# Up projection of a mixture-of-experts kernel in units of 512 tokens instead of 256

## The chip, the cores and the metric

The kernel runs on one core of a Trainium2 chip. The metric is the device time of one execution in microseconds (us), from runs of the whole program; a profiled execution gives the spans and waits below. Engines are named as in the profile: PE is TensorE (PEld its weight loads, PEldq its sequencer), DVE is VectorE, ACT is ScalarE, POOL is GpSimd, and SP issues plain DMAs.

## What is computed

For x of shape (8, 1024, 256), in float32, with D = 256, FF = 512, 16 experts, the two best per token, and a capacity of 1280 rows per expert (8192 tokens x 2 / 16 x 1.25):

```
x = x + 0.5 * ffn(layernorm(x))
x = x + attention(layernorm(x))          # one causal head, 256 wide, per batch row
x = x + 0.5 * ffn(layernorm(x))

ffn:  probs = sigmoid(x @ gate_w.T);  top_vals, sel = top_k(probs, 2);  weights = top_vals / sum
      each expert takes its first 1280 picks, in token order:  padded[e, c, :]
      h = gelu(padded[e] @ w1[e])        # 256 -> 512, the up projection
      y = h @ w2[e]                      # 512 -> 256, the down projection
      out[token] = sum over its two picks of weight * y
```

## The kernel before

Four phases follow one another: routing of the first ffn, its expert stage (`m1`), attention together with the routing of the second ffn, and the second expert stage (`m2`). Both expert stages come from one function, `expert_phase`. In the first, rows are fetched by gathers of POOL (L867) and results stored by SP (L826); in the second, rows are fetched by plain DMAs of SP (L815) and results added to the output by indirect DMAs of POOL (L877, the scatter).

An expert's 1280 rows are ten tiles of 128 and are worked on as five groups of 256 (`GRP = 2` tiles, `GT = 256`, `GPE = 5`). One turn of the loop (`body`) does a pair of experts, ten groups j = 0 to 9 (`PAIR`); there are eight pairs (`NPAIR`), the first and the last written out and the six between in a hardware loop. Where an expert was chosen by fewer tokens, its fifth group has one tile or none: `where_taken` (L923 to L939) branches on the count, read into a register at L1018 at the start of each `body`, between the full form, a one-tile form and `none`, which issues only a tiny matmul (`small`, L941) to keep the semaphores counting.

A group passes these steps. PE transposes its rows into a PSUM bank `px` (`turn`, four transposes, L952). Products are done in float32r with a split into a high and a low part, three products for one: ACT copies the bank to `xh` (L1036), DVE subtracts to get `xl` (L1077). PE multiplies up (`mm_up`, L977): four blocks of FF, each two blocks of D times three pairs of operands, 24 matmuls with 256 moving columns each. ACT applies gelu to two blocks at a time (`gelu`, L1044), DVE splits the result into `hh` (L1087) and `hl` (L1089). PE multiplies down (`mm_down`, L1004): here the hidden values are the 128-wide weight blocks and w2 is the moving operand with 256 columns, 24 matmuls a group. ACT copies or weights the result (`weight`, L1054 in the first stage, L1059 in the second).

The order is written by hand. Each engine runs, for each j, the turning step of group j + 2, the up step of group j + 1 and the down step of group j (`ahead(i, j, 2, ...)`, `ahead(i, j, 1, ...)`):

```
turn(0, 0)
turn(0, 1)
mm_up(0, 0)
in_turn(pe, 0, end, body)
...
    ahead(i, j, 2, turn)
    ahead(i, j, 1, mm_up)
    mm_down(i, j)
```

`x`, `h` and their splits have two buffers each, chosen by j % 2; gathered rows have ten (`NXG`), fetched seven groups ahead (`AHEAD`), results five (`NYO`). The up projection has two PSUM regions of two banks, the down projection two banks. DVE also splits the next expert's weights, one of four parts after each of the groups 1 to 4. Ahead of the second stage SP issues the rows of groups 0 and 1, then 1 MB of weights for the second expert, then the rows of groups 2 to 6; in the first stage it issues that load once group 1 is gathered.

## Time and profile before

| | |
|---|---|
| time, median of 3 runs | 1708.35 us (1708.25 to 1708.77) |
| the profiled execution's own time | 1707.72 us |
| its span, first to last instruction | 1706.0 us |
| mean granted TensorE clock | 0.95 of full speed |
| PE busy / weight loads | 1462.6 us (86%) / 1381.0 us (81%) |
| DVE, ACT, POOL busy | 1089.8 (64%), 690.2 (40%), 836.8 us (49%) |
| HBM traffic over the span | 136 GB/s |

The span is cut into phases by what runs: routing to about 169 us, the first expert stage to 616, attention to 1250, the second expert stage to the end. Busy times are sums of durations of one engine without overlap counted twice; a busy PE is not a PE at its peak. The time from the start of one matmul to the start of the next, the step, is what a stream of matmuls takes; a matmul's own duration includes filling and draining and overlaps the next.

### The profile page before, as it was taken

To read this page: it belongs to the slowest core of one execution; us is meant where nothing else is said; L and a number is where in the kernel's file an instruction comes from. 1 tells how busy PE (TensorE), PEld (TensorE's weight loads), DVE (VectorE), ACT (ScalarE), POOL (GpSimd) and SP (SyncE) were. 2 spreads that over 40 slices of the span, in tenths; PEclk is the share of its full clock that TensorE was granted. 3 is DMA by queue.
4 is the path that set the end of the run, shared out by engine and by line. 5 is a ranking of instruction groups with operands and counts; after the bars stand their busy time and mean duration, and the time that the engine had idled before them with its cause. 6 is when DMAs were issued, how large, how long until landed. Compare 5 with 4: busy or idle time off the path is not lost. (4 is left out here: it accounts for less than half of the span.)

```text
span 1706.0 us, 32392 instructions
## 1 busy us (share of the span) xinstructions
PE 1462.6 (86%) x10972; PEld 1381.0 (81%) x10973; DVE 1089.8 (64%) x2829; ACT 690.2 (40%) x1348; POOL 836.8 (49%) x809
## 2 busy tenths in 40 slices
PE   5896899999999946899797797979259999999996
PEld 4674899999999945788686686868259999999995
DVE  4998656666676635777575575755246666776763
ACT  3431334443444414455344353434124444454442
POOL 2434733343344133544655747434726555676665
PEclk9999999999999977999898898989579999999998
DMA  4440656566566443343442334412257676777753
GB/s 151 147 131 25 199 178 191 178 194 200 162 214 190 140 162 98 124 131 109 139 137 92 130 107 148 127 44 90 94 154 149 127 148 122 154 132 159 158 92 44
DMA packets 186175, 233.33 MB, mean 137 GB/s; under 512 B 15328, under 2 KB 164320, under 8 KB 186080
## 3 DMA queue, kind: packets, MB, share of 16 engines
q1 hardware_dynamic: 143072, 154.44, 28.7%
q0 software_dynamic: 43008, 77.63, 20.6%
q8 instruction: 58, 0.95, 0.2%
q14 instruction: 37, 0.30, 0.1%
HBM read 121.00 MB, written 111.02 MB: 136 GB/s over the span
## 5 line engine op out<-in xcount | busy, mean ns | idle before, releaser
L877 POOL DMA_INDIRECT out<-m_yo,m_xg x160 | 262.3, 1639 | 194.4 <-ACT m_yo L1059 126.7
L1004 PE MATMUL psum<-m_w2h,m_hh 128*128 128x256 f32 x1092 | 310.9, 285 | 0.0
L1004 PE MATMUL psum<-m_w2l,m_hh 128*128 128x256 f32 x1092 | 308.9, 283 | 0.0
L1004 PE MATMUL psum<-m_w2h,m_hl 128*128 128x256 f32 x1092 | 308.9, 283 | 0.0
L867 POOL DMA_INDIRECT m_xg<-rows,m_gidx x160 | 166.4, 1040 | 223.4 <-ACT m_yo L1054 191.3
L1044 ACT ACTIVATE m_h<-psum 128x512 f32<-128x512 f32 x320 | 189.1, 600 | 192.0 <-PE psum L977 189.9
L1077 DVE TENSOR_TENSOR m_xl<-psum,m_xh 128x512 fp32r<-128x512 f32 x160 | 110.3, 689 | 198.2 <-ACT m_xh L1036 197.9
L977 PE MATMUL psum<-m_xh,m_w1h 128*128 128x256 f32 (+1 forms) x1112 | 235.6, 293 | 0.6 <-DVE m_xl L1077 0.6
L1089 DVE TENSOR_TENSOR m_hl<-m_h,m_hh 128x512 fp32r<-128x512 f32 x320 | 222.7, 696 | 11.0
L977 PE MATMUL psum<-m_xl,m_w1h 128*128 128x256 f32 (+1 forms) x1112 | 224.7, 284 | 0.0
L977 PE MATMUL psum<-m_xh,m_w1l 128*128 128x256 f32 (+1 forms) x1112 | 224.5, 284 | 0.0
L1004 PEld LDWEIGHTS psum<-m_w2l,m_hh 128*128 128x128 f32 x1092 | 209.5, 192 | 0.0
L1004 PEld LDWEIGHTS psum<-m_w2h,m_hl 128*128 128x128 f32 x1092 | 209.5, 192 | 0.0
L1004 PEld LDWEIGHTS psum<-m_w2h,m_hh 128*128 128x128 f32 x1092 | 209.4, 192 | 0.0
L1087 DVE CAST m_hh<-m_h 128x512 fp32r<-128x512 f32 x320 | 142.0, 444 | 96.1 <-ACT m_h L1044 95.1
L1305 POOL DMA_INDIRECT at_yb<-y,pick_slot x128 | 125.3, 979 | 149.0 <-DVE at_xa L1566 58.8
L977 PEld LDWEIGHTS psum<-m_xh,m_w1l 128*128 128x128 f32 x1112 | 174.1, 193 | 0.0
L977 PEld LDWEIGHTS psum<-m_xh,m_w1h 128*128 128x128 f32 x1112 | 173.3, 193 | 1.0 <-DVE m_xl L1077 1.0
L977 PEld LDWEIGHTS psum<-m_xl,m_w1h 128*128 128x128 f32 x1112 | 173.8, 192 | 0.0
L483 POOL DMA_INDIRECT rows<-at_route_xn,at_route_to_slot x128 | 125.5, 981 | 41.6 <-issue 38.0
L952 PE MATMUL psum<-ident,m_xg 128*128 128x128 f32 x546 | 85.1, 279 | 56.4 <-DMA m_xg<-rows 38.0
L1036 ACT ACTIVATE m_xh<-psum 128x512 fp32r<-128x512 f32 x160 | 95.4, 596 | 82.6 <-PE psum L952 82.3
(210 smaller groups left out, 3029.4 us busy)
## 6 DMA issues: line engine op xcount, KB each, us to landing
rows<-m_empty SPq DMA_DIRECT2D x16, 1440.0 KB
m_xg<-rows SPq DMA_DIRECT2D x80, 288.0 KB, 3.3
y<-m_yo SPq DMA_DIRECT2D x80, 256.0 KB, 2.3
raw<-w SPq DMA_DIRECT2D x32, 512.0 KB, 5.1
m_raw<-w SPq DMA_DIRECT2D x32, 512.0 KB, 5.2
r_xc<-x SPq DMA_DIRECT2D x16, 512.0 KB, 4.2
rows<-r_xn SPq DMA_DIRECT2D x8, 1024.0 KB, 7.2
at_xa<-x SPq DMA_DIRECT2D x16, 512.0 KB, 5.2
```

The costliest lines, as they stand in the source:

```text
L483: pool.indirect_dma_start(self.rows[:, :], bass.IndirectOffsetOnAxis(self.to_slot[:, g:g + 1], axis=0), self.xn_of(c)[:, j, :], None,).the ...
L867: pool.indirect_dma_start(xg[b][:, t, :], None, rows[:, :], bass.IndirectOffsetOnAxis(gidx[j // GPE][:, k:k + 1], axis=0),).then_inc(gathe ...
L877: pool.indirect_dma_start(stream[:, :], bass.IndirectOffsetOnAxis(xg[j % NXG][:, t, TOKEN:TOKEN + 1].bitcast(U32), axis=0), yo[b][:, t, :] ...
L952: last = pe.transpose(px[j % 2][:, k * P:(k + 1) * P], xg[b][:, t, d * P:(d + 1) * P], s.ident[:])
L977: last = pe.matmul(out, a[w][:, d, f * P:(f + 1) * P], b[p][:, d, 0:n_rows], start=(n == 0), stop=(n == 3 * DC - 1))
L1004: last = pe.matmul(out, a[p][:, f, t * P:(t + 1) * P], b[w][:, f, :], start=(n == 0), stop=(n == 3 * FC - 1))
L1036: act.activation(xh[j % 2][:], px[j % 2].rearrange("p (d t) -> p d t", d=DC), ACT.Copy).then_inc(x_hi, 1)
L1044: act.activation(h[p][:, 2 * q:2 * q + 2, :], ph[p][:, q * BANK:(q + 1) * BANK].rearrange("p (f t) -> p f t", f=2), ACT.Gelu).then_inc(act ...
L1077: dve.tensor_tensor(xl[j % 2][:].rearrange("p d t -> p (d t)"), px[j % 2], xh[j % 2][:].bitcast(F32).rearrange("p d t -> p (d t)"), ALU.su ...
L1087: dve.tensor_copy(hh[p][:, rows, :], h[p][:, rows, :]).then_inc(h_hi, 1)
L1089: dve.tensor_tensor(hl[p][:, rows, :], h[p][:, rows, :], hh[p][:, rows, :].bitcast(F32), ALU.subtract).then_inc(h_lo, 1)
L1305: pool.indirect_dma_start(yb[g % NYB][:], None, s.y1[:, :], bass.IndirectOffsetOnAxis(s.pick_slot[:, at:at + 1], axis=0),).then_inc(y_in[g ...
```

## The change

The up projection works on units: groups 0 and 1 of an expert joined, groups 2 and 3 joined, group 4 alone (`UNIT_GROUPS = (2, 2, 1)`), six units a pair of experts. A joined unit has 512 moving columns a matmul, so 24 matmuls serve two groups. `xh`, `xl`, `h`, `hh` and `hl` are twice as wide and chosen by unit; each of the four PSUM banks of the up projection holds one 128-row block of FF for 512 tokens (or two blocks for 256 in the single unit). Gelu and the split of h work on parts of 512 values a partition as before: four parts in a joined unit, two in the single one (`UNIT_PARTS`). The pipeline of every engine steps by units: turn unit u + 2, up unit u + 1, then down the groups of unit u one after another. The down projection, the fetching of rows, the stores, scatters and weight loads keep their size. The four parts of the weight split come two after unit 0 and two after unit 1.

```diff
+QT = 2 * GT
+UNIT_GROUPS = (2, 2, 1)
+UNIT_PARTS = (4, 4, 2)
+UPE = len(UNIT_GROUPS)
+UNITS = 2 * UPE
+PARTS = 2 * sum(UNIT_PARTS)
...
-        xh = [sb(f"xh{i}", [P, DC, GT], F32R) for i in range(2)]
-        xl = [sb(f"xl{i}", [P, DC, GT], F32R) for i in range(2)]
-        h = [sb(f"h{i}", [P, FC, GT], F32) for i in range(2)]
-        hh = [sb(f"hh{i}", [P, FC, GT], F32R) for i in range(2)]
-        hl = [sb(f"hl{i}", [P, FC, GT], F32R) for i in range(2)]
+        xh = [sb(f"xh{i}", [P, DC, QT], F32R) for i in range(2)]
+        xl = [sb(f"xl{i}", [P, DC, QT], F32R) for i in range(2)]
+        h = [sb(f"h{i}", [P, FC, QT], F32) for i in range(2)]
+        hh = [sb(f"hh{i}", [P, FC, QT], F32R) for i in range(2)]
+        hl = [sb(f"hl{i}", [P, FC, QT], F32R) for i in range(2)]
...
-        ph = [psum[:, (2 + 2 * i) * BANK:(4 + 2 * i) * BANK] for i in (0, 1)]
+        ph = [psum[:, (2 + q) * BANK:(3 + q) * BANK] for q in range(4)]
...
+        def bank_read(eng, i, u, q):
+
+            before = first_part(u - 1) + q if UNIT_PARTS[(u - 1) % UPE] > q else first_part(u - 2) + q
+            after(eng, act_h, i * PARTS + before + 1)
 
...
-                def mm_up(i, j):
+                def mm_up(i, u):
+
+                    last_group = groups_of(u)[-1]
 
                     def some(tiles):
-                        p, w, n_rows = j % 2, j // GPE, tiles * P
-                        pe.wait_ge(x_lo, i * PAIR + j + 1)
-                        if j % GPE == 0:
+                        p, w = u % 2, u // UPE
+                        quad = UNIT_GROUPS[u % UPE] == 2
+                        n_rows = QT if quad else tiles * P
+                        pe.wait_ge(x_lo, i * PAIR + last_group + 1)
+                        if u % UPE == 0:
                             pe.wait_ge(w_split, (i * 2 + w) * 4 + 2)
                         for f in range(FC):
-                            if f % 2 == 0:
-                                after(pe, act_h, (i * PAIR + j - 2) * 2 + f // 2 + 1)
-                            out = ph[p][:, f * GT:f * GT + n_rows]
+                            q = f if quad else f // 2
+                            if quad or f % 2 == 0:
+                                bank_read(pe, i, u, q)
+                            at = 0 if quad else f % 2 * GT
+                            out = ph[q][:, at:at + n_rows]
...
-                            if f % 2:
+                            if quad or f % 2:
                                 last.then_inc(up, 1)
 
                     def none():
-                        pe.wait_ge(x_lo, i * PAIR + j + 1)
+                        pe.wait_ge(x_lo, i * PAIR + last_group + 1)
                         for q in range(2):
-                            pe.wait_ge(act_h, (i * PAIR + j - 2) * 2 + q + 1)
-                            small(ph[j % 2][:, q * BANK:(q + 1) * BANK], up)
-
-                    where_taken(j, some, none)
+                            bank_read(pe, i, u, q)
+                            small(ph[q], up)
+
+                    where_taken(last_group, some, none)
 
                 def mm_down(i, j):
 
                     def some(tiles):
-                        p, w = j % 2, j // GPE
-                        pe.wait_ge(h_lo, (i * PAIR + j + 1) * 2)
+                        u, w = unit_of(j), j // GPE
+                        p, at = u % 2, columns(j).start
+                        pe.wait_ge(h_lo, i * PARTS + first_part(u + 1))
                         after(pe, weighted, (i * PAIR + j - 1) * GRP)
                         if j % GPE == 0:
                             pe.wait_ge(w_split, (i * 2 + w) * 4 + 4)
                         for t in range(tiles):
...
                     for w in range(2):
                         chosen_by[w] = pe.value_load(s.chosen_by[0:1, bass.ds(i * 2 + w, 1)], min_val=0,
                                                      max_val=T * TOPK)
-                    for j in range(PAIR):
-                        ahead(i, j, 2, turn)
-                        ahead(i, j, 1, mm_up)
-                        mm_down(i, j)
+                    for u in range(UNITS):
+                        ahead(i, u, 2, turn_unit, UNITS)
+                        ahead(i, u, 1, mm_up, UNITS)
+                        for j in groups_of(u):
+                            mm_down(i, j)
+
+                def turn_unit(i, u):
+                    for j in groups_of(u):
+                        turn(i, j)
 
                 chosen_by = [None, None]
-                turn(0, 0)
-                turn(0, 1)
+                turn_unit(0, 0)
+                turn_unit(0, 1)
                 mm_up(0, 0)
                 in_turn(pe, 0, end, body)
 
...
             def _(act):
                 def x_high(i, j):
                     act.wait_ge(turned, i * PAIR + j + 1)
-                    after(act, up, (i * PAIR + j - 1) * 2)
-                    act.activation(xh[j % 2][:], px[j % 2].rearrange("p (d t) -> p d t", d=DC),
+                    u = unit_of(j)
+                    after(act, up, i * PARTS + first_part(u - 1))
+                    act.activation(xh[u % 2][:, :, columns(j)], px[j % 2].rearrange("p (d t) -> p d t", d=DC),
                                    ACT.Copy).then_inc(x_hi, 1)
 
-                def gelu(i, j):
-                    p = j % 2
-                    for q in range(2):
-                        act.wait_ge(up, (i * PAIR + j) * 2 + q + 1)
-                        after(act, h_lo, (i * PAIR + j - 2) * 2 + q + 1)
-                        act.activation(h[p][:, 2 * q:2 * q + 2, :],
-                                       ph[p][:, q * BANK:(q + 1) * BANK].rearrange("p (f t) -> p f t", f=2),
-                                       ACT.Gelu).then_inc(act_h, 1)
+                def x_high_unit(i, u):
+                    for j in groups_of(u):
+                        x_high(i, j)
+
+                def gelu(i, u):
+                    after(act, h_lo, i * PARTS + first_part(u - 1))
+                    for q in range(UNIT_PARTS[u % UPE]):
+                        act.wait_ge(up, i * PARTS + first_part(u) + q + 1)
+                        act.activation(part_of(h, u, q), part_of_bank(u, q), ACT.Gelu).then_inc(act_h, 1)
 
...
                 def body(i):
-                    for j in range(PAIR):
-                        ahead(i, j, 2, x_high)
-                        ahead(i, j, 1, gelu)
-                        weight(i, j)
-
-                x_high(0, 0)
-                x_high(0, 1)
+                    for u in range(UNITS):
+                        ahead(i, u, 2, x_high_unit, UNITS)
+                        ahead(i, u, 1, gelu, UNITS)
+                        for j in groups_of(u):
+                            weight(i, j)
+
+                x_high_unit(0, 0)
+                x_high_unit(0, 1)
                 gelu(0, 0)
                 in_turn(act, 0, end, body)
 
             @block.vector
             def _(dve):
                 def x_low(i, j):
+                    p = unit_of(j) % 2
                     dve.wait_ge(x_hi, i * PAIR + j + 1)
-                    dve.tensor_tensor(xl[j % 2][:].rearrange("p d t -> p (d t)"), px[j % 2],
-                                      xh[j % 2][:].bitcast(F32).rearrange("p d t -> p (d t)"),
-                                      ALU.subtract).then_inc(x_lo, 1)
-
-                def split_h(i, j):
-                    p = j % 2
-                    after(dve, down, i * PAIR + j - 1)
-                    for q in range(2):
-                        rows = slice(2 * q, 2 * q + 2)
-                        dve.wait_ge(act_h, (i * PAIR + j) * 2 + q + 1)
-                        dve.tensor_copy(hh[p][:, rows, :], h[p][:, rows, :]).then_inc(h_hi, 1)
-                        dve.wait_ge(h_hi, (i * PAIR + j) * 2 + q + 1)
-                        dve.tensor_tensor(hl[p][:, rows, :], h[p][:, rows, :], hh[p][:, rows, :].bitcast(F32),
+                    dve.tensor_tensor(xl[p][:, :, columns(j)], px[j % 2].rearrange("p (d t) -> p d t", d=DC),
+                                      xh[p][:, :, columns(j)].bitcast(F32), ALU.subtract).then_inc(x_lo, 1)
+
+                def x_low_unit(i, u):
+                    for j in groups_of(u):
+                        x_low(i, j)
+
+                def split_h(i, u):
+                    after(dve, down, i * PAIR + first_group(u - 1))
+                    for q in range(UNIT_PARTS[u % UPE]):
+                        n = i * PARTS + first_part(u) + q + 1
+                        dve.wait_ge(act_h, n)
+                        dve.tensor_copy(part_of(hh, u, q), part_of(h, u, q)).then_inc(h_hi, 1)
+                        dve.wait_ge(h_hi, n)
+                        dve.tensor_tensor(part_of(hl, u, q), part_of(h, u, q), part_of(hh, u, q).bitcast(F32),
                                           ALU.subtract).then_inc(h_lo, 1)
 
...
                 def body(i):
-                    for j in range(PAIR):
-                        ahead(i, j, 2, x_low)
-                        ahead(i, j, 1, split_h)
-                        part = j % GPE - 1
-                        if part >= 0 and j < GPE:
-                            split_w(i, 1, part)
-                        elif part >= 0 and i is not end:
-                            split_w(i + 1, 0, part)
+                    for u in range(UNITS):
+                        ahead(i, u, 2, x_low_unit, UNITS)
+                        ahead(i, u, 1, split_h, UNITS)
+                        for part in ((0, 1), (2, 3), ())[u % UPE]:
+                            if u < UPE:
+                                split_w(i, 1, part)
+                            elif i is not end:
+                                split_w(i + 1, 0, part)
 
                 for part in range(4):
                     split_w(0, 0, part)
-                x_low(0, 0)
-                x_low(0, 1)
+                x_low_unit(0, 0)
+                x_low_unit(0, 1)
                 split_h(0, 0)
```

What stands in a row on PE shows the two places that matter most. The names are those of the code: `ident` and `m_xg` for the transposes of gathered rows, `m_xh` and `m_xl` with `m_w1h` and `m_w1l` for the up projection.

PE before, the first rows of the first expert stage:

```order
L644 UNCONDITIONAL_BRANCH
L923 UNCONDITIONAL_BRANCH
L952 MATMUL psum<-ident,m_xg 128x128 x8
L977 MATMUL psum<-m_xh,m_w1h 128x256 x2
L977 MATMUL psum<-m_xl,m_w1h 128x256 x2
L977 MATMUL psum<-m_xh,m_w1l 128x256 x2
```

PE after the change, the same place:

```order
L650 UNCONDITIONAL_BRANCH
L965 UNCONDITIONAL_BRANCH
L994 MATMUL psum<-ident,m_xg 128x128 x16
L1025 MATMUL psum<-m_xh,m_w1h 128x512 x2
L1025 MATMUL psum<-m_xl,m_w1h 128x512 x2
L1025 MATMUL psum<-m_xh,m_w1l 128x512 x2
```

Sixteen transposes, of four groups, now stand ahead of the first product, where eight stood; the products are twice as wide.

PE before, from the last down projection of a pair of experts (its empty form) over the loop's jump to the next pair:

```order
L941 MATMUL psum<-ident_bf,ones_bf 128x16
L936 UNCONDITIONAL_BRANCH
L75 REGISTER_ALU
L75 COMPARE_AND_BRANCH
L1018 TENSOR_LOAD chosen_by
L1018 ISA x2
L1018 TENSOR_LOAD chosen_by
L1018 ISA x2
L952 MATMUL psum<-ident,m_xg 128x128 x4
L977 MATMUL psum<-m_xh,m_w1h 128x256 x2
```

PE after the change, the same place:

```order
L1067 TENSOR_LOAD chosen_by
L1067 ISA x2
L1067 TENSOR_LOAD chosen_by
L1067 ISA x2
L973 COMPARE_AND_BRANCH
L994 MATMUL psum<-ident,m_xg 128x128 x4
L973 UNCONDITIONAL_BRANCH
L976 COMPARE_AND_BRANCH
```

The first turn of a pair was that of group 2, without a condition; now it is that of unit 2, the fifth group, and two branches stand before the next up projection.

## Rows read from the trace of the kernel before

**Rows 1.** Windows: busy us (and instructions) per engine, clock, DMA, from 300 to 400.
```profile
300.00:400.00 100.00, 99.95 (x845) 99.50 (x843) 67.19 (x109) 42.01 (x75) 38.99 (x41) 1.00 0.62 192
```

**Rows 2.** Chain that ended last, pieces: start us, us, what; one group.
```profile
1655.44 0.44 PE psum L952 x4
1655.88 2.88 PE psum L977 x24
```

**Rows 3.** Groups by shape: busy us, mean ns, idle before.
```profile
L1004 PE MATMUL psum<-m_w2h,m_hh 128*128 128x256 f32 x1092 | 310.9, 285 | 0.0
...
L977 PE MATMUL psum<-m_xh,m_w1h 128*128 128x256 f32 x1072 | 227.7, 294 | 0.6 <-DVE m_xl L1077 0.6
```

**Rows 4.** Timeline of PE, attention's q and k projection: start us, us, what.
```profile
713.36 0.48 PE L1363 MATMUL psum<-at_xTh,at_wh 128*128 128x512 f32 x1
...
714.60 0.39 PE L1363 MATMUL psum<-at_xTh,at_wl 128*128 128x512 f32 x1
...
724.12 0.40 PE L1363 MATMUL psum<-at_xTh,at_wl 128*128 128x512 f32 x1
```

**Rows 5.** Timeline of PE, up projection just behind transposes.
```profile
1261.05 0.48 PE L977 MATMUL psum<-m_xh,m_w1h 128*128 128x256 f32 x2
1261.37 0.40 PE L977 MATMUL psum<-m_xl,m_w1h 128*128 128x256 f32 x2
```

**Rows 6.** Timeline of PE, attention's scores; four steps between these.
```profile
951.37 0.40 PE L1363 MATMUL psum<-at_qkh,at_qkl 128*128 128x512 f32 x1
...
952.30 0.33 PE L1363 MATMUL psum<-at_qkh 128*128 128x384 f32 x1
```

**Rows 7.** Waits of PE, 190 to 620 and 1262 to 1690: total us, times, longest.
```profile
PE psum L952 <- issue: 4.6, 3, 1.6
...
PE psum L952 <- issue: 2.2, 3, 0.9
```

**Rows 8.** Branch on PE's sequencer (ns, first and last start), and timeline of PE.
```profile
L931 PEldq COMPARE_BRANCH  x1: 208/208/208, 397.9 to 397.9; - x1
...
400.08 0.18 PE L941 MATMUL psum<-ident_bf,ones_bf 128*128 128x16 bf16 x1
401.87 0.43 PE L952 MATMUL psum<-ident,m_xg 128*128 128x128 f32 x2 [1.60 <-issue]
```

**Rows 9.** Start of the first expert stage; landing is that of the 179.91 gather.
```profile
177.76 1.11 PE L952 MATMUL psum<-ident,m_xg 128*128 128x128 f32 x4 [1.47 <-DMA m_xg<-rows,m_gidx]
178.53 0.78 PE L977 MATMUL psum<-m_xh,m_w1h 128*128 128x256 f32 x2
179.91 0.95 POOL L867 DMA_INDIRECT m_xg<-rows,m_gidx  x1 [0.30 <-issue]
...
DMA to landing us min/median/max: 5.1/5.1/5.1
```

**Rows 10.** Start of the second; landings are those of the two issues from 1252.55.
```profile
1256.02 0.80 PE L977 MATMUL psum<-m_xh,m_w1h 128*128 128x256 f32 x2 [0.56 <-DVE m_xl L1077]
...
1252.55 1.02 SPq L815 DMA_DIRECT2D m_xg<-rows  x2
...
DMA to landing us min/median/max: 7.1/7.2/7.3
```

**Rows 11.** Timeline of ACT and POOL at the kernel's end, groups 7 to 9.
```profile
1686.12 0.84 ACT L1059 ACTIVATE m_yo<-psum,m_xg 128x256 f32<-128x256 f32 x2 [2.28 <-PE psum L1004]
...
1687.76 1.65 POOL L877 DMA_INDIRECT out<-m_yo,m_xg  x1 [2.44 <-ACT m_yo L1059]
...
1697.17 1.55 POOL L877 DMA_INDIRECT out<-m_yo,m_xg  x1 [0.30 <-issue]
```

**Rows 12.** Costliest groups of the page: busy us, mean ns, idle before.
```profile
L1044 ACT ACTIVATE m_h<-psum 128x512 f32<-128x512 f32 x320 | 189.1, 600 | 192.0 <-PE psum L977 189.9
...
L1089 DVE TENSOR_TENSOR m_hl<-m_h,m_hh 128x512 fp32r<-128x512 f32 x320 | 222.7, 696 | 11.0
...
L1087 DVE CAST m_hh<-m_h 128x512 fp32r<-128x512 f32 x320 | 142.0, 444 | 96.1 <-ACT m_h L1044 95.1
```

More of the change, by code:

```diff
@@ L789, in expert_phase, with ahead, first_group, first_part @@
         px = [psum[:, i * BANK:(i + 1) * BANK] for i in (0, 1)]
-        ph = [psum[:, (2 + 2 * i) * BANK:(4 + 2 * i) * BANK] for i in (0, 1)]
+        ph = [psum[:, (2 + q) * BANK:(3 + q) * BANK] for q in range(4)]
         po = [psum[:, i * BANK:(i + 1) * BANK] for i in (6, 7)]
         end = NPAIR - 1
-        def ahead(i, j, n, part):
-            if j + n < PAIR:
+        def ahead(i, j, n, part, of=PAIR):
+            if j + n < of:
                 part(i, j + n)
             elif i is not end:
-                part(i + 1, j + n - PAIR)
+                part(i + 1, j + n - of)
+        def first_group(u):
+            return u // UPE * GPE + sum(UNIT_GROUPS[:u % UPE])
+        def first_part(u):
+            return u // UPE * sum(UNIT_PARTS) + sum(UNIT_PARTS[:u % UPE])
+        def groups_of(u):
+            return range(first_group(u), first_group(u) + UNIT_GROUPS[u % UPE])
+        def unit_of(j):
+            return [u for u in range(UNITS) if j in groups_of(u)][0]
+        def columns(j):
+            k = j - first_group(unit_of(j))
+            return slice(k * GT, (k + 1) * GT)
+        def part_of(buf, u, q):
+            if UNIT_GROUPS[u % UPE] == 2:
+                return buf[u % 2][:, q, :]
+            return buf[u % 2][:, 2 * q:2 * q + 2, 0:GT]
+        def part_of_bank(u, q):
+            return ph[q] if UNIT_GROUPS[u % UPE] == 2 else ph[q].rearrange("p (f t) -> p f t", f=2)
+        def bank_read(eng, i, u, q):
+            before = first_part(u - 1) + q if UNIT_PARTS[(u - 1) % UPE] > q else first_part(u - 2) + q
+            after(eng, act_h, i * PARTS + before + 1)
         with nc.Block() as block:
@@ L999, in some @@
                         for t in range(tiles):
-                            out = po[p][:, t * D:(t + 1) * D]
+                            out = po[j % 2][:, t * D:(t + 1) * D]
                             n = 0
@@ L1003, in some @@
                                 for a, b in ((hh, w2h), (hh, w2l), (hl, w2h)):
-                                    last = pe.matmul(out, a[p][:, f, t * P:(t + 1) * P], b[w][:, f, :],
+                                    last = pe.matmul(out, a[p][:, f, at + t * P:at + (t + 1) * P], b[w][:, f, :],
                                                      start=(n == 0), stop=(n == 3 * FC - 1))
@@ L1009, in none @@
                     def none():
-                        pe.wait_ge(h_lo, (i * PAIR + j + 1) * 2)
+                        pe.wait_ge(h_lo, i * PARTS + first_part(unit_of(j) + 1))
                         pe.wait_ge(weighted, (i * PAIR + j - 1) * GRP)
```

## The prediction

> **What bounds the kernel now.** I read the windows of busy time first, then the groups by shape, then the chain and PE's waits. Inside an expert stage TensorE (PE) is practically always busy: 99.95 of the 100 us from 300 to 400, with VectorE (DVE) at 67 and ScalarE (ACT) at 42 [rows 1]. So in both expert stages every nanosecond of PE's stream counts, and other engines count only where PE must wait for them. The chain shows one group as PE sees it: 0.44 us for four transposes, then 24 matmuls of the up projection in 2.88 us, that is 0.120 us a step [rows 2]; the down projection has the same 24 steps of 0.120. The steps, not the durations, are the price: the matmuls overlap, so their mean duration of 0.28 to 0.29 us [rows 3] says nothing on throughput.
>
> How much work is there? The 256-wide form of the up projection has 1072 records for each of its three operand pairs, 3216 in all [rows 3]. Four groups of each of 16 experts in two stages are 128 groups x 24 = 3072; the other 144 are 6 fifth groups. The down projection has 3 x 1092 = 3276 = 3072 + 6 x 24 + 5 x 12: five more fifth groups had one tile, and 32 - 11 = 21 were empty. Hence 64 joined pairs of groups are certain, and the fifth unit is mostly nothing on PE.
>
> **Term 1, the joined products.** Removed: 64 x 48 = 3072 matmuls of 256 columns, and as many weight loads. Added: 64 x 24 = 1536 of 512 columns with the same weights. Removed time: 64 x 48 x 0.120 = 368.6 us. What a 512-wide step costs is in the attention stage: the q and k projection has the same form, a 128x128 float32r weight block and a moving operand of 512 contiguous columns, with DVE and ACT busy beside it. A burst of 48 starts at 713.36, its sixth matmul at 714.60 and its 48th at 724.12 [rows 4]: 42 steps in 9.52 us, 0.2267 each, against 0.240 for two of 256. Both fit "columns at 2.4 GHz plus 0.0133": 0.1067 + 0.0133 and 0.2133 + 0.0133. The first five steps took 1.24 instead of 1.13; but the first product after transposes is 0.08 late at 256 columns also (two steps in 0.32 instead of 0.24 [rows 5]), so I charge 0.03 a burst. A joined burst is 24 x 0.2267 + 0.03 = 5.47 us against 5.76: **-18.6 us** in 64. Bounds: 64 x (5.76 - 5.44) = 20.4 saved at best; the attention scores, also 512 wide, step by 0.93/4 = 0.2325 [rows 6], and at that rate 64 x (5.73 - 5.58) = 9.6 is saved. I take the projection, because its operands and its uninterrupted bursts are those of the changed code.
>
> The Trainium skill (TensorE: Matmul & The Clock Gate, "Back-to-back issue gap") puts a warm back-to-back gap at columns over 2.4 GHz plus about 2.5 ns. By it joining saves 2.5 ns a pair, 1536 x 0.0025 = 3.8 us, less the 1.9 for the bursts' starts, and the sum below would be +5.7. The trace differs: its fixed part is 13.3 ns at both widths [rows 2, 4].
>
> **Term 2, the loop's end.** Where the last fifth group of a pair of experts is empty, PE idles between the small matmul of its down projection and the next transposes: 4.6 us in three places in the first stage, 2.2 in three in the second [rows 7]. PE's queue does the branches, the loop jump and two register loads there. It reaches the first branch at 397.9 and the next transposes start at 401.87 [rows 8]: 3.9 us of sequencing, while the products issued before it last only until 400.08. 17 of them were still to come when it started ((400.08 - 397.9)/0.120, about 18). With joined products the same number ahead is 17 x 0.227 = 3.9 us, which covers it. But the first turn of an iteration is now that of a fifth group with its own branches (0.2 each, estimated from the branch's 208 ns in [rows 8]), so I leave 0.65 us at three places of the first stage and nothing in the second, where the idle is shorter: 6.8 - 2.0 = **-4.8**. Bounds: 0 and -6.8.
>
> **Term 3, the first stage's start.** Now two units, four groups, must be turned before the first product. Before, the first product stood behind two turns and began at 178.53. The last gather of the fourth group starts at 179.91 and lands 5.1 us later, at 185.0 [rows 9]; its turn at the slow rate of the start takes about 0.8 (177.76 to 178.53), so the first product starts at 185.8. That is 7.3 later, less two turns of 0.44 now done: **+6.4**. What runs beside these gathers is a load of 1 MB of weights that SP issues once group 1 is in; were the landing as fast as that of the earlier groups (2.8 us), it would be 4.1. That slow rate (0.193 a transpose, against 0.11 later) hits the first products before and after alike; up to 1.3 more if it lasts longer, since PE now stands still more between the turns.
>
> **Term 4, the second stage's start.** The first product began at 1256.02. The rows of groups 2 and 3 are issued at 1252.55 and half a microsecond later, behind 1 MB of weights, and land after 7.1 to 7.3 [rows 10]: 1259.65 and 1260.35. Two turns at the slow rate (0.8 each) end at 1261.3: 5.3 later, less 0.87: **+4.4**, between 3.5 and 5.5.
>
> **Term 5, the end.** The kernel ends on GpSimd (POOL) adding rows to the output. The scatter of group 7 of the last pair starts 1.64 after its down projection is through (1686.12 to 1687.76), and six transfers follow at 1.88 apart to the last at 1697.17 [rows 11]. After the change, groups 5, 6, 7 and 8 come 2.9 apart instead of 6.2, faster than the 3.76 that POOL needs for one, so the queue runs full from group 5. From the end of group 8's down projection: before 11.3 + 1.6 - 2.9 = 10.0, now 10 transfers, 18.8 + 1.6 - 8.8 = 11.6: **+1.6**, between 0 and 3. In the first stage plain stores on SP take this place, one issue a group, so I add nothing there.
>
> **What costs nothing, and its cover.** ACT and DVE do the same work in the same shapes (gelu 0.60, cast 0.44, subtraction 0.70, each of 128x512 [rows 12]), on other slices. The tightest point is the empty fifth unit: PE's cycle of it is two turns and one burst, 0.87 + 5.47. The down projection of the next unit needs the last gelu and split of that burst, 0.6 + 1.14 and about as much queued, some 2 to 3 us after the burst, and PE has the next burst, 5.47 us, in between; margin 3 us. DVE has a third of its time free [rows 1], and the splits of weights are kept out of the cycle of the fifth unit. Gathers run seven groups ahead and the turn now up to four groups ahead instead of two; the row buffer still comes free some four groups, 24 us, before it is read. Loads, stores and scatters keep their number and order on SP and POOL.
>
> **Sum:** -18.6 - 4.8 + 6.4 + 4.4 + 1.6 = -11.0 us. Against the profiled execution's 1707.7 us that is 1696.7; the median of the runs lies 0.6 above, so I say **1697.3**.
>
> **The rivals.** (A) *A joined product costs by the column, and the width saves little* (the slower end). For it: the scores' 0.2325, with single steps of 0.236; what could do it is a product that waits for the next weight block rather than for its own columns. Against it: 42 even steps of 0.2267. With a step g the sum is -64 x (5.73 - 24g) - 4.8 + 12.4. It is zero at g = 0.234; at 0.240, two old steps, it is +9.5 and 1718; at 0.2325 it is -2.0 and 1706. The rule of the page quoted above is a case of this rival, with a third of its chance. (B) *A new wait at unit boundaries*: DVE or ACT comes too late in the short cycle of the empty fifth unit. Each 0.35 us in 32 experts takes the 11 us away; 0.2 would give 1704. For it: units are coarser, and nothing in this trace ran so. Against: the margins above. (C) *The starts are cheap*: landings at 2.8 us and no longer stretch at the slow rate, all boundary idle gone and 20.4 saved: -20.4 - 6.8 + 4.1 + 3.5 = -19.6, 1689.
>
> **How the numbers follow.** The measurement can tell 0.2%, 3.4 us. Forecast with its sizes (-18 to -4): 0.64. C: 0.10. A: 0.15, of which a third slower, a third within, a third still a small gain. B: 0.11, half of it slower, half within. Faster by over 0.2%: 0.64 + 0.10 + 0.05 = 0.79; within: 0.05 + 0.05 = 0.11; slower: 0.10. The range goes from C's 1689 to 1706, where A stands at the scores' rate.
>
> **What would show it.** Right: 1536 up matmuls of 128x512 with steps of 0.227; chain pieces of 24 in 5.4 to 5.5 us; PE's idle on "issue" before the transposes near 2 us; first products near 185.8 and, counted from the stage's start, 5.3 later in the second stage; scatters without gap from group 5 of the last pair. Wrong: steps of 0.233 or more (A), PE waiting for m_hl or m_xl inside a stage (B), or PE waiting for gathers after the start, which I have priced at nothing.

## Result and profile after

The changed kernel takes 1696.26 us (median, 1695.03 to 1700.07); the kernel before, run beside it, 1708.3. The ratio is 0.9934, with a 95% interval from 0.9916 to 0.9951: 11.3 us faster by the ratio, 12.0 by the two medians. The profiled execution took 1695.37 us, over a span of 1693.6.

First the window in the middle of the first expert stage (us, then busy us and instructions of PE, PEld, DVE, ACT, POOL, then clock, DMA share, GB/s):

```profile
300.00:400.00 100.00, 99.35 (x684) 91.62 (x683) 68.18 (x110) 41.54 (x74) 39.48 (x41) 1.00 0.59 184
```

PE still bounds the stage [rows 1]. It is busy as long as before, with 684 matmuls instead of 845. Next, from the costliest groups of the page (busy us, mean ns, idle before):

```profile
L1025 PE MATMUL psum<-m_xh,m_w1h 128*128 128x512 f32 (+2 forms) x600 | 183.1, 386 | 0.4
...
L1147 DVE CAST m_hh<-m_h 128x512 fp32r<-128x512 f32 x320 | 143.1, 447 | 69.0 <-ACT m_h L1102 66.4
```

The up projection has 3 x 600 matmuls, 1536 of them 512 wide; ACT and DVE do what they did [rows 12]. What a step gained is read from the chain of waits (start us, us, what): one expert with an empty fifth group, after the change.

```profile
1543.56 0.87 PE psum L994 x8
1544.43 5.47 PE psum L1025 x24
1549.90 0.05 PE psum L983 x2
1549.95 5.54 PE psum L1025 x24
1555.50 5.75 PE psum L1053 x48
1561.25 0.87 PE psum L994 x8
1562.12 0.03 PE psum L983 x2
1562.16 5.86 PE psum L1053 x48
1568.01 0.87 PE psum L994 x8
```

The cycle from 1543.56 to 1568.01 is 24.45 us long: 16 transposes, 48 joined products, 96 down products. The same expert cycle before:

```profile
1498.74 0.44 PE psum L952 x4
...
1523.82 0.44 PE psum L952 x4
```

That is 25.08 us, without an idle piece in it. The joined form saves 0.63 an expert, 0.315 a pair of groups.

The first stage's start after the change, timeline of PE (start us, us, what, idle before):

```profile
174.77 1.11 PE L994 MATMUL psum<-ident,m_xg 128*128 128x128 f32 x4 [9.70 <-DMA m_xg<-rows,m_gidx]
...
182.04 1.12 PE L994 MATMUL psum<-ident,m_xg 128*128 128x128 f32 x4 [3.60 <-DMA m_xg<-rows,m_gidx]
184.13 1.12 PE L994 MATMUL psum<-ident,m_xg 128*128 128x128 f32 x4 [0.97 <-DMA m_xg<-rows,m_gidx]
184.90 1.20 PE L1025 MATMUL psum<-m_xh,m_w1h 128*128 128x512 f32 x2
```

The first product stands at 184.90 instead of 178.53 [rows 9]; PE waits 3.60 for the third group's rows and 0.97 for the fourth's. The second stage's start:

```profile
1245.13 1.12 PE L994 MATMUL psum<-ident,m_xg 128*128 128x128 f32 x4 [37.92 <-DMA m_xg<-rows]
...
1252.14 1.97 PE L994 MATMUL psum<-ident,m_xg 128*128 128x128 f32 x8 [4.47 <-DMA m_xg<-rows]
1253.76 1.20 PE L1025 MATMUL psum<-m_xh,m_w1h 128*128 128x512 f32 x2
```

PE's waits inside the stages, 190 to 616 and 1240 to 1690 (total us, times, longest):

```profile
PE psum L983 <- issue: 0.9, 2, 0.6
...
PE psum L983 <- issue: 1.7, 3, 0.8
```

Beside these the list has only the waits for rows at the second start; no wait for `m_hl` or `m_xl` is left. The idle that the list names at the loop's jump is 2.6 us in five places where it was 6.8 in six [rows 7]. Last the tail, timeline of POOL:

```profile
1668.07 1.55 POOL L919 DMA_INDIRECT out<-m_yo,m_xg  x1 [5.16 <-ACT m_yo L1115]
...
1684.82 1.55 POOL L919 DMA_INDIRECT out<-m_yo,m_xg  x1 [0.30 <-issue]
```

Ten scatters follow one another at 1.86 us.

Where the time went, cut at PE's first transpose of a stage and its last small product of the last fifth group (us, from the two timelines):

| | to first stage | first stage | attention | second stage | rest of the span |
|---|---|---|---|---|---|
| before | 175.2 | 439.9 | 638.5 | 436.4 | 16.1 |
| after | 174.8 | 433.0 | 637.4 | 429.8 | 18.7 |
| difference | -0.4 | -6.9 | -1.1 | -6.7 | +2.6 |

The two stages gave 13.5 us, the tail took 2.6 back, and 1.5 lie in phases that the change doesn't touch.

### The profile page after: what moved, and what is told of

It is laid out like the page before. It is cut to its first block and busy times, and to the rows that moved or that the text cites. A ratio compares the mean times of both kernels' runs of the same rounds, so it can differ in the third digit from the quotient of the medians.

```text
span 1693.6 us, 28886 instructions
## 1 busy us (share of the span) xinstructions
PE 1439.0 (85%) x9436; PEld 1292.6 (76%) x9437; DVE 1090.6 (64%) x2829; ACT 689.7 (41%) x1348; POOL 841.5 (50%) x809
## 5 line engine op out<-in xcount | busy, mean ns | idle before, releaser
L919 POOL DMA_INDIRECT out<-m_yo,m_xg x160 | 269.0, 1681 | 183.6 <-ACT m_yo L1115 111.8
L1102 ACT ACTIVATE m_h<-psum 128x512 f32<-128x512 f32 x320 | 189.8, 602 | 186.3 <-PE psum L1025 185.8
L1135 DVE TENSOR_TENSOR m_xl<-psum,m_xh 128x512 fp32r<-128x512 f32 x160 | 104.9, 687 | 204.6 <-ACT m_xh L1091 203.9
L1025 PE MATMUL psum<-m_xh,m_w1h 128*128 128x512 f32 (+2 forms) x600 | 183.1, 386 | 0.4
L1025 PE MATMUL psum<-m_xl,m_w1h 128*128 128x512 f32 (+2 forms) x600 | 176.6, 376 | 0.0
L1025 PE MATMUL psum<-m_xh,m_w1l 128*128 128x512 f32 (+2 forms) x600 | 176.1, 375 | 0.0
L1423 PE MATMUL psum<-at_vh,at_pTh 128*128 128x256 f32 x288 | 87.0, 302 | 49.4 <-DVE at_route_xc L1697 49.4
L1025 PEld LDWEIGHTS psum<-m_xl,m_w1h 128*128 128x128 f32 x600 | 110.4, 189 | 20.8
L994 PE MATMUL psum<-ident,m_xg 128*128 128x128 f32 x546 | 76.6, 282 | 58.4 <-DMA m_xg<-rows 42.7
L1025 PEld LDWEIGHTS psum<-m_xh,m_w1l 128*128 128x128 f32 x600 | 110.2, 189 | 21.0
L1091 ACT ACTIVATE m_xh<-psum 128x512 fp32r<-128x512 f32 x160 | 89.2, 602 | 90.2 <-PE psum L994 89.8
```

The costliest lines, as they stand in the source:

```text
L919: pool.indirect_dma_start(stream[:, :], bass.IndirectOffsetOnAxis(xg[j % NXG][:, t, TOKEN:TOKEN + 1].bitcast(U32), axis=0), yo[b][:, t, :] ...
L994: last = pe.transpose(px[j % 2][:, k * P:(k + 1) * P], xg[b][:, t, d * P:(d + 1) * P], s.ident[:])
L1025: last = pe.matmul(out, a[w][:, d, f * P:(f + 1) * P], b[p][:, d, 0:n_rows], start=(n == 0), stop=(n == 3 * DC - 1))
L1091: act.activation(xh[u % 2][:, :, columns(j)], px[j % 2].rearrange("p (d t) -> p d t", d=DC), ACT.Copy).then_inc(x_hi, 1)
L1102: act.activation(part_of(h, u, q), part_of_bank(u, q), ACT.Gelu).then_inc(act_h, 1)
L1135: dve.tensor_tensor(xl[p][:, :, columns(j)], px[j % 2].rearrange("p (d t) -> p d t", d=DC), xh[p][:, :, columns(j)].bitcast(F32), ALU.subt ...
```

## Experiments

All start from the changed kernel, and each was timed beside the kernel before. Since attention differs by itself (last experiment), an edit is judged by the duration of the stage in its profile, cut as above, and only then by the median. Changed kernel: stages 433.0 and 429.8.

### e1_halves: the products 256 wide again, the units kept

```diff
-                            n = 0
-                            for a, b in ((w1h, xh), (w1h, xl), (w1l, xh)):
...
-                                    last = pe.matmul(out, a[w][:, d, f * P:(f + 1) * P], b[p][:, d, 0:n_rows],
+                            for c in range(0, n_rows, GT):
+                                e = min(c + GT, n_rows)
+                                n = 0
+                                for a, b in ((w1h, xh), (w1h, xl), (w1l, xh)):
...
+                                        last = pe.matmul(out[:, c:e], a[w][:, d, f * P:(f + 1) * P], b[p][:, d, c:e],
```

> The unit pipeline stays, but each up product of a joined unit is issued as two of 256 columns (first group, then second, in the same bank). Theory (the gain is the fixed 13.3 ns a matmul): bursts of 48 in 5.76 us instead of 24 in 5.47, +18.6 us, and the queue holds only 17 x 0.120 us ahead at the loop's end again, +2 to +5: about 1717 to 1720 us, 9 to 12 above the kernel before. Rival (the regrouping of the pipeline, fewer changes between products and transposes, is what gained): 1696 to 1700.

Measured: 1724.10 us (1722.91 to 1725.28), ratio to before 1.0088 [1.0074, 1.0102]; 27.8 above the changed kernel, where at most 24 were expected. The first stage takes 446.5 and the second 443.2, 13.5 and 13.4 more than after the change. The expert cycle, in the chain of waits:

```profile
1510.57 0.87 PE psum L994 x8
...
1518.20 5.74 PE psum L1027 x48
...
1535.61 0.87 PE psum L994 x8
```

The cycle is 25.04 us, 0.59 above 24.45, which is 18.9 us in 32 experts: the width by itself carries the whole of the gain in the cycle (0.63), and the regrouping almost none. The rest of the excess is at the loop's jump. Waits of PE, 190 to 625 and 1260 to 1710:

```profile
PE psum L983 <- issue: 3.2, 5, 1.1
PE psum L994 <- issue: 1.4, 2, 0.9
...
PE psum L983 <- issue: 4.7, 6, 1.1
```

9.3 us in all against 2.6. Wide products thus cover the jump, as they would if PE's sequencer runs a fixed number of matmuls ahead. With narrow ones the new order of units is worse at the jump than the old one was (6.8). The likely reason is that a turn with branches now comes first; no run separates it.

### e2_first_burst_early and e7: the first burst ahead of the second unit's turns

```diff
                 turn_unit(0, 0)
-                turn_unit(0, 1)
                 mm_up(0, 0)
+                turn_unit(0, 1)
```

with the same exchange for ACT and DVE.

> The first unit is multiplied before the second unit is turned, on PE, ACT and DVE. Theory (starts cost 6.4 + 4.4 because the first product waits behind four landings): the first products come at about 178.1 and 1247.9 instead of 184.9 and 1253.8, and PE then waits 1 to 2 us for x_low of unit 1 in each stage: 8 to 9 us less than the changed kernel, 1687 to 1689. Rival (the starts cost little, since the time is given back by later work): within 2 us of the changed kernel.

Measured: 1703.06 (1700.84 to 1706.93), ratio 0.9970 [0.9960, 0.9981]. The expectation failed by 14 us: the stages take 436.6 and 430.9, longer than after the change. The first burst did start early, at 179.97, but PE then ran dry. Timeline of all engines behind it:

```profile
189.00 2.39 POOL L956 MEMSET m_empty<- 128x2720 f32 x1
...
189.14 2.70 DVE L1147 CAST m_hh<-m_h 128x512 fp32r<-128x512 f32 x1 [0.22 <-ACT m_h L1102]
```

and of PE alone:

```profile
193.31 0.17 PE L983 MATMUL psum<-ident_bf,ones_bf 128*128 128x16 bf16 x1 [3.96 <-DVE m_xl L1135]
193.81 1.22 PE L1025 MATMUL psum<-m_xh,m_w1h 128*128 128x512 f32 x2 [0.33 <-DVE m_xl L1135]
194.83 1.05 PE L1025 MATMUL psum<-m_xl,m_w1h 128*128 128x512 f32 x2
195.68 0.63 PE L1025 MATMUL psum<-m_xh,m_w1l 128*128 128x512 f32 x1
```

Two things add up. The second unit's `x_low` now stands on DVE behind the whole split of the first burst, and one cast of that split takes 2.70 us where [rows 12] has a mean of 0.44; it ran beside a memset of POOL. Then, after 3.96 us of standing, the next burst steps at 0.43 us a product again (two steps in 1.02 with the start's delay, then two in 0.85) and the start has been paid for twice. The windows of PE show it (columns as above):

```profile
185.00:190.00 5.00, 4.34 (x22) 3.41 (x20) 3.13 (x5) 2.69 (x5) 4.08 (x5) 0.91 0.38 102
190.00:195.00 5.00, 1.36 (x4) 1.10 (x5) 4.41 (x5) 0.68 (x2) 4.25 (x5) 0.77 0.13 38
195.00:200.00 5.00, 5.00 (x15) 3.85 (x14) 1.15 (x3) 1.19 (x2) 4.05 (x5) 0.55 0.35 105
```

The granted clock goes from 0.91 to 0.55 behind the window in which PE was busy for 1.36 of 5 us.

e7 adds one line to tell whether the memset did it: POOL holds its memset until the first four groups are split.

```diff
+                    pool.wait_ge(x_lo, 4)
```

> As e2, but POOL's memset of 128x2720 waits for the fourth x_low. Theory (in e2 one cast of DVE took 2.70 us instead of 0.43 while that memset ran, and PE waited for it): the cast takes 0.43 again, PE's wait in the first stage falls from 4.0 to about 1.7, and the clock may hold: 2 to 4 us less than e2, 1699 to 1701. Rival (the long cast is not the memset's doing): as e2, 1703.

Measured: 1698.92 (1695.65 to 1703.09), ratio 0.9939 [0.9926, 0.9951]; first stage 433.3, 3.3 less than e2. DVE in the same place, and PE's wait:

```profile
189.53 0.43 DVE L1148 CAST m_hh<-m_h 128x512 fp32r<-128x512 f32 x1
```

```profile
PE psum L984 <- DVE m_xl L1136: 1.7, 1, 1.7
```

The cast takes 0.43 again and PE waits 1.7 instead of 4.0. So 2.3 us of the stall were the memset's, and 1.7 the order's. The memset's part is settled; the early burst still brings nothing over the changed kernel (433.0). The clock did not hold: after the wait PE's products run at 0.23 at first and then, from 193.62 to 196.18, step at 0.427. The time lies just under the 1699 to 1701 expected.

The same long cast stands in kernels where PE doesn't feel it: 3.03 us from 188.47 in the changed kernel, beside the memset from 188.67, and 2.95 us in e6. It costs time only where PE's next product stands behind it.

The Trainium skill (SBUF — State Buffer, "SBUF: two separate sides") says that a DVE operation in a two-port mode and a GpSimd operation exclude each other for their whole length, and that the one that starts first goes first. That this cast is of that kind is taken here, not shown. By that rule the cast would run only once the memset is through, at 191.39, and end 0.43 later, at 191.82. The trace agrees: the cast ends at 191.84. In the changed kernel too the cast ends 0.45 behind the memset (191.50 and 191.05), though its recorded start is the earlier one by 0.2, so the recorded starts don't show which of the two went first.

### e3_rows_before_weights: rows of groups 2 and 3 ahead of 1 MB of weights

```diff
-                    for j in range(2):
+                    for j in range(4):
                         take(0, j)
                     load(1, 1)
-                    for j in range(2, AHEAD):
+                    for j in range(4, AHEAD):
```

> Second stage only: SP issues the rows of groups 2 and 3 ahead of the 1 MB of weights. Theory (they wait behind the weights in the queues): they land about 3 us after their issue and the first product starts 3.5 to 4.5 us earlier, 1692 to 1693. Rival (landing is limited by all the traffic together, whatever its order): less than 1 us.

Measured: 1693.62 (1692.05 to 1696.66), ratio 0.9915 [0.9902, 0.9929]; second stage 426.2, 3.5 less. Timeline of PE:

```profile
1246.81 1.97 PE L994 MATMUL psum<-ident,m_xg 128*128 128x128 f32 x8 [38.05 <-DMA m_xg<-rows]
1249.59 1.97 PE L994 MATMUL psum<-ident,m_xg 128*128 128x128 f32 x8 [0.81 <-DMA m_xg<-rows]
1251.21 1.20 PE L1025 MATMUL psum<-m_xh,m_w1h 128*128 128x512 f32 x2
```

The wait of 4.47 is now 0.81. The weights had stood ahead of the rows that the change made urgent. From the stage's first transpose to the first product it is 4.4 us instead of 8.6, 4.2 less; 0.7 of it is lost again, as more products of the first burst run at the slow rate (up to 1253.9).

### e4_loads_after_burst: the loop's loads behind an unconditional burst

In each turn of the loop, PE issues the up projection of unit 1 before it reads the two counts:

```diff
                 def body(i):
+                    mm_up(i, 1)
...
                     for u in range(UNITS):
                         ahead(i, u, 2, turn_unit, UNITS)
-                        ahead(i, u, 1, mm_up, UNITS)
+                        if u > 0:
+                            ahead(i, u, 1, mm_up, UNITS)
```

ACT and DVE do their up step of unit 1 ahead of the turning step of unit 2 in the same way.

> The two register loads of a pair stand behind the first up burst of the pair instead of ahead of it (ACT and DVE follow the order). Theory (PE's idle at the small matmul, 0.9 + 1.7 us in five places, is the sequencer's loads and branches): these idles go, 2 to 2.6 us less than the changed kernel, 1694. Rival: the loads then show behind the burst, no change.

Measured: 1695.37 (1690.73 to 1698.64), ratio 0.9923 [0.9909, 0.9937]; stages 430.4 and 427.4, that is 2.6 and 2.3 less, where the expectation had 2 to 2.6 for both together; the median moved by 0.9 only. PE has no wait on issue left in either stage. That is 4.9 us for 2.6 of idle that the wait lists had named. The starts show the rest. The first of the five places, in the changed kernel:

```profile
247.63 0.28 PE L1053 MATMUL psum<-m_w2h,m_hl 128*128 128x256 f32 x1
248.22 0.18 PE L983 MATMUL psum<-ident_bf,ones_bf 128*128 128x16 bf16 x1 [0.31 <-issue]
248.52 0.72 PE L1025 MATMUL psum<-m_xh,m_w1h 128*128 128x512 f32 x2
```

and in e4:

```profile
247.33 0.28 PE L1053 MATMUL psum<-m_w2h,m_hl 128*128 128x256 f32 x1
247.45 0.63 PE L1025 MATMUL psum<-m_xh,m_w1h 128*128 128x512 f32 x2
```

From the last down product to the next up product it is 0.89 us instead of 0.12, where the list names 0.31: it counts from the end of the last product and stops at the small matmul. In the five places these stretches are 0.89, 1.08, 0.82, 1.41 and 1.07, together 4.7 more than five times 0.12, which is nearly the whole 4.9. Whether the register loads or the branches of the empty turn make the gap is not separated: e4 puts both behind the burst.

### e5_load_after_gathers and e6_burst_in_halves: the first stage's start

e5 holds the one weight load of the start until all four groups are gathered:

```diff
-                    sp.wait_ge(gathered[1], 16 * GRP)
+                    sp.wait_ge(gathered[3], 16 * GRP)
```

> First stage only: the load of 1 MB of weights is issued when group 3 is gathered instead of group 1. Theory (that load slows the last gathers): the third and fourth groups land 2.8 us after their gathers start instead of about 4 to 5, the first product comes 1 to 2 us earlier: 1694 to 1695. Rival (the gathers are late because POOL issues them one after another, 1.25 us apart): under 0.5 us, no change.

Measured: 1696.74 (1695.86 to 1699.93), ratio 0.9933 [0.9921, 0.9946]; first stage 431.0, 2.0 less. Timeline of PE:

```profile
180.12 1.12 PE L994 MATMUL psum<-ident,m_xg 128*128 128x128 f32 x4 [1.39 <-DMA m_xg<-rows,m_gidx]
...
183.46 1.20 PE L1025 MATMUL psum<-m_xh,m_w1h 128*128 128x512 f32 x2
```

The stage's first transpose stands at 175.17 here, at 174.77 after the change. Counted from it, the third group comes 2.3 us sooner and the first product 1.9: the load did slow the gathers. The median shows none of it, since attention took 640.3 in this profile; as a time, the expectation missed.

e6 puts half of the first burst between the turns of the two units, with gelu and split cut alike:

```diff
                 turn_unit(0, 0)
+                mm_up(0, 0, (0, 1))
                 turn_unit(0, 1)
-                mm_up(0, 0)
+                mm_up(0, 0, (2, 3))
```

> Both stages: the second unit is turned in the middle of the first up burst, after two of its four blocks; ACT and DVE follow. Theory (e2 lost because PE stood still 4.0 and 3.4 us for x_low of the second unit behind the first unit's splits, and its clock fell back to 1.2 GHz for the next burst): no such wait, the first burst starts 4.9 us (first stage) and about 5 us (second stage) earlier, half of it at the low clock before the rows of the second unit have landed: 2 to 4 us a stage less than the changed kernel, 1688 to 1692. Rival (any product before the second unit's rows only brings the low clock forward): 1695 to 1699.

Measured: 1691.04 (1689.12 to 1694.89), ratio 0.9902 [0.9887, 0.9916]; stages 428.7 and 427.2, that is 4.3 and 2.6 less. Timeline of PE:

```profile
180.06 1.22 PE L1025 MATMUL psum<-m_xh,m_w1h 128*128 128x512 f32 x2 [1.41 <-DVE m_xl L1137]
...
184.50 0.67 PE L1025 MATMUL psum<-m_xh,m_w1l 128*128 128x512 f32 x2
185.00 1.03 PE L994 MATMUL psum<-ident,m_xg 128*128 128x128 f32 x8
185.79 0.71 PE L1025 MATMUL psum<-m_xh,m_w1h 128*128 128x512 f32 x2
```

The expectation held. Twelve products fill the wait for the gathers, the turns find their rows landed, and the second half starts at once. What was wrong in e2 was the dose: a whole burst pushes `x_low` of the next unit behind four parts of split, half a burst behind two.

### e8_combined, e9_all_four, e10_changed_again

e8 is e3 + e4 + e6.

> e3, e4 and e6 together. If their gains are of separate places they add up, -2.6, -1 to -4.9 and -3 to -7, less what e3 and e6 share in the second stage's start: 1685 to 1690. If they take from the same wait, about 1692.

Measured: 1690.12 (1686.99 to 1692.49), ratio 0.9893 [0.9879, 0.9908]; stages 426.2 and 424.1, at the very end of the range expected. In the first stage the gains of e4 and e6 add up (2.6 + 4.3 = 6.9, measured 6.8). In the second those of e3, e4 and e6 would be 8.5 and 5.7 came: e3 and e6 shorten the same start. e9 adds e5.

> The edits of e3, e4, e5 and e6 together: the first burst in halves of two row groups each, rows before weights at the second start, value loads behind the first burst, the one load of the first start behind all gathers. Theory: the landings still pace the first stage's start, so the later load takes another 1 to 2 us off the first stage beside e8_combined: first stage 424 to 425.5 us from its first transpose to its last small product (e8: 426.18), second stage about 424 (e8: 424.13). With the attention phase between 637.4 and 641 us the time is 1685 to 1689. Rival: the halves of the burst already cover the late landings, then the first stage stays at 426 and the time at 1687 to 1690 like e8.

Measured: 1683.86 (1682.41 to 1684.88), ratio 0.9847 [0.9834, 0.9861], the fastest of all; stages 426.5 and 424.3. Its time lies below even the theory's range, but its stages are the rival's: the first did not get shorter than e8's, since the half burst had already filled the wait that the late load shortens. What e9's profiled execution has over e8's (1683.86 and 1686.99) is attention, 637.6 against 641.0. By the stages e5's edit brings nothing here, and e9 is no faster than e8.

e10 is the changed kernel once more, untouched.

> The changed kernel once more, untouched, beside the kernel before on this chip. Theory: its two stages again take 433.0 and 429.8 us within 1 us, and the time is 1695 to 1698; where it differs from 1696.26 the difference is in the attention phase (637.35 us in its first profile, up to 642.9 in those of other kernels whose attention code is the same). Rival: the stages themselves differ by 2 us or more from run to run; then the stage durations by which the experiments were read carry that error too.

Measured: 1701.16 (1698.08 to 1702.13), ratio 0.9947 [0.9933, 0.9960]. Its stages take 432.4 and 429.2, within 0.6 of the first profile, as expected; the time lies above the expected range, since attention takes 643.8, 6.4 more for the same code. A stage that an experiment leaves alone moved by up to 0.8 (432.2 in e3's first stage). So the stage durations hold to 0.8 us, and a median alone does not tell edits of 2 or 3 us apart. The window of PE in attention, here

```profile
740.00:750.00 10.00, 5.33 (x21) 4.44 (x22) 9.41 (x17) 1.65 (x4) 3.39 (x3) 0.66 0.11 31
```

has PE busy for 5.33 of 10 us at a clock of 0.66, where the first profile of the changed kernel has 8.96 and 1.00. In it PE waits 5.3 us for a DVE subtraction, and DVE's timeline shows what that stood behind:

```profile
740.52 3.49 DVE L1626 SCALAR_TENSOR_TENSOR at_xa<-at_yb,pick_wt,at_xa 128x256 f32<-128x256 f32 x2 [3.34 <-DMA at_yb<-y,pick_slot]
```

DVE waits 3.34 us for gathered rows, and then two multiplications take 3.49 us, beside an addition of POOL (128x1024, 2.35 us from 741.37); in the first profile the wait is 1.68 and the two take 0.88, before POOL's addition begins. The traces of e7 and e8, with 642.9 and 641.0 us of attention, have the same place once each: waits of 3.3 and 3.2, then 3.55 and 3.66, and 6.6 us of waiting on PE. So a late gather pushes DVE's work beside POOL's addition. Why the gather is late in some executions is open, and no edit tested this.

## Why the prediction was right

1697.3 was predicted, 1696.26 measured, within the range. Term by term, against the first profiles of both kernels:

- **Joined products, -18.6.** 64 pairs x 0.315 = -20.2. A joined burst is 5.47 and 5.54 long where 5.47 was forecast. The four narrow bursts of the cycle before took 2.87 three times and 2.97 once, together 11.58 against 11.01: 0.57 of the 0.63. The rest is mostly the transposes, 1.81 in four pieces and 1.74 in two, which the forecast had at no gain. e1 confirms cause and size: 18.9 us for the width alone. The rival of a price by the column is out. The width gives 0.59/48 = 12.3 ns for each product saved, near the 13.3 read from [rows 2, 4]. The 2.5 ns a gap that the prediction quoted from the Trainium skill (TensorE: Matmul & The Clock Gate, "Back-to-back issue gap") do not hold for this stream; the section gives them for the gap of isolated matmuls.
- **Loop end, -4.8.** 6.8 to 2.6 is -4.2 by the wait lists. The size held roughly, the place did not. The prediction left 0.65 us at jumps behind an empty fifth group. Those are now covered, and the idle stands, for instance at 247.9 to 248.2, where the last fifth group is taken and a turn with an empty fifth group comes first. The mechanism, a fixed number of products ahead, is supported by e1 (narrow: 9.3 us) and e4 (burst first: none), though the number was never measured. Read by starts, as under e4, the six places cost 7.7 before and some smaller delays 1.1, against 4.7 and about 0.5 after: about -3.6.
- **First start, +6.4.** First product 184.90 against 185.8 forecast. From the stage's first transpose it is +6.8, less 0.87 for two turns done, plus 0.9 for the slow rate of the start: the first burst took 7.92 us, 2.4 over its later length, where that of before took 4.44, 1.5 over. Together +6.8. The longer stretch at that rate was named as "up to 1.3 more", and 0.9 came.
- **Second start, +4.4.** +6.1 from the first transpose, less 0.87, gives +5.2. But the first burst took 6.09 us, 0.5 over its later length, where that of before took 4.67, 1.7 over, so 1.2 came back: +4.0. e3 shows that 3.5 of it is the weights' place in SP's queue.
- **The end, +1.6.** From the last matmul of group 8 to the last scatter's start, 8.3 before and 10.05 after: +1.7. The forecast had 10.0 and 11.6: it let six transfers follow the one at 1687.76, where five do (9.41 us to 1697.17), and ten where nine do. The same transfer too many stands on both sides and falls out of the difference. From the last small product it is +2.7, because before the change that product itself waited 0.8 for the empty group's split.
- **No cost on ACT and DVE.** Right in the loop: no wait for `m_hl` or `m_xl`. The new wait at unit boundaries did not come, but e2 shows how near it is at a start, as soon as something delays DVE.

By these terms -20.2 - 4.2 + 6.8 + 4.0 + 1.7 = -11.9. The two stages and the rest of the span give -6.9 - 6.7 + 2.6 = -11.0, so about 1 us is too much; with the loop's end read by starts the sum is -11.3 and 0.3 remains. 1.5 more came from phases that the change leaves alone. The mechanisms and, within 2 us, the terms were right. That the total came within 1.1 us of the median is partly luck, and errors of opposite sign in the first two terms cancelled: a second measurement of the same kernel gave 1701.16, 8.7 us below the kernel before beside it (1709.83).

## What to carry to other kernels

A stream of matmuls that PE bounds gains its fixed part per instruction when the moving operand gets wider, and the step is to be read from starts, not from durations. Joining units also joins what must have landed before the first product: look at once at the queue that feeds the start (rows ahead of weights), and give PE part of a burst, not the whole, to fill the wait. A list of waits understates what a gap costs: read the starts on both sides of it. Judge small edits by the duration of the stage they touch, and run the same kernel twice to know how much of a total is its own.

## What the hardware showed beside this

- A DVE cast of 128x512 took 2.70 us beside a POOL memset of 2.39, and 0.43 with the memset moved away (e2, e7). Beside the same memset it took 3.03 in the changed kernel.
- After a wait of 3.96 us PE's 512-wide products stepped at 0.427 instead of 0.227, in stretches with a granted clock down to 0.55 (e2). At the starts it is the same: the changed kernel steps at 0.427 from 184.90 to about 190, and in the second stage takes 1.00 for its first two products (1253.76 to 1254.76). The granted clock doesn't always tell it: in e6 the products from 181.08 to 184.50 step at 0.43 also, in this window:

```profile
180.00:185.00 5.00, 4.94 (x12) 3.84 (x13) 1.13 (x3) 1.18 (x2) 3.57 (x5) 1.00 0.86 270
```

Here the clock column says 1.00, while 512 columns in 0.427 us are 1.2 a nanosecond, the lower of the two levels; the steps decide.
- 1 MB of weights ahead in SP's queue held back rows by 3.7 us (4.47 to 0.81, e3), and beside gathers delayed the third group by 2.3 us (e5).
